# Half masks with their own signal, a last unit summed by rows, and earlier output stores in a graph-attention kernel

**Trace summary.** One profiled execution on the slowest core, in us unless ns is written; L12 is line 12 of the kernel. 1 busy time (PEld: TensorE's weight loads), 2 busy tenths in 40 slices (PEclk: granted clock), 3 DMA queues, 4 the chain that ended last, 5 costly groups with the idle time before them and its releaser, 6 DMA issues.

```text
span 177.6 us, 2953 instructions
## 1 busy us (share of the span) xinstructions
PE 153.0 (86%) x992; PEld 126.3 (71%) x992; DVE 121.2 (68%) x348; ACT 83.7 (47%) x249; POOL 10.5 (6%) x32
## 2 busy tenths in 40 slices
PE   0629959997859999899989999998789999899982
PEld 0327717766446757567667999997789989789972
DVE  0995695938999944988968836672595395573852
ACT  2568894999569134122336333345034354323421
POOL 2101701000050010000000000000000000000000
PEclk9999988999999999999999999999999999999999
DMA  6999999999999999999999999999999999999567
GB/s 156 400 430 430 419 443 424 428 435 421 428 428 439 415 421 426 443 417 428 423 421 430 423 422 423 423 428 416 429 429 426 420 411 423 426 417 412 216 238 244
DMA packets 8947, 71.64 MB, mean 403 GB/s; under 512 B 994, under 2 KB 1763, under 8 KB 3811
## 3 DMA queue, kind: packets, MB, share of 16 engines
q1 hardware_dynamic: 8352, 71.18, 96.1%
q10 hardware_dynamic: 578, 0.26, 0.6%
HBM read 69.34 MB, written 2.10 MB: 402 GB/s over the span
## 4 chain that ended last, share of the span: by engine, by line
DMA 69%; DVE 13%; PE 8%; issue 4%; SPq 2%; ACT 2%; DVEq 0%; ACTq 0%
DMA ring<-adj 69%; DVE mask L610 7%; PE bank L998 7%; DVE features L632 1%; DVE weighted L843 1%; ACT mask L520 1%; DVE mask L618 1%; PE bank L1075 1%; ACT weighted L434 1%; SPq L331 1%; DVE high_bits L711 1%; DVE sums_T L737 1%; PE bank L1132 1%; DVE x_sb L903 0%; SPq L337 0%
## 5 line engine op out<-in xcount | busy, mean ns | idle before, releaser
L610 DVE TENSOR_SCALAR mask<-ring 128x1536 fp32r<-128x1536 int32 (+2 forms) x69 | 63.9, 943 | 39.1 <-DMA ring<-adj 36.2
L998 PE MATMUL bank<-features,mask 128*128 128x258 f32 x512 | 66.0, 286 | 3.8 <-DVE mask L610 3.4
L998 PEld LDWEIGHTS bank<-features,mask 128*128 128x128 f32 x512 | 62.7, 189 | 5.9 <-DVE mask L610 5.2
L520 ACT ACTIVATE mask<-ring,half_steep 128x512 fp32r<-128x512 int32 x41 | 27.8, 719 | 58.6 <-DMA ring<-adj 58.5
L971 PE MATMUL bank<-mask,features 128*128 128x512 f32 x128 | 39.2, 431 | 10.1 <-DVE mask L610 5.4
L971 PEld LDWEIGHTS bank<-mask,features 128*128 128x128 f32 x128 | 24.2, 201 | 22.7 <-DVE mask L610 10.0
L976 PE MATMUL bank<-mask,features 128*128 128x512 f32 x128 | 36.1, 405 | 0.0
L976 PEld LDWEIGHTS bank<-mask,features 128*128 128x128 f32 x128 | 25.3, 197 | 6.1
L434 ACT ACTIVATE weighted<-relu,w_over_std 128x128 f32<-128x128 f32 x32 | 10.1, 391 | 4.4 <-DVE w_over_std L703 4.3
L1031 PE MATMUL bank<-mask,w_cols 128*32 128x512 bf16 x128 | 9.4, 414 | 2.2 <-ACT lines L493 2.2
L445 ACT ACTIVATE relu<-x_sb,neg_mean 128x128 f32<-128x128 f32 x32 | 9.8, 388 | 3.1 <-DVE neg_mean L641 3.1
(11 more groups left out here) (99 smaller groups left out, 94.4 us busy)
## 6 DMA issues: line engine op xcount, KB each, us to landing
ring<-adj SPq DMA_DIRECT2D x15, 2048.0 KB, 17.5
ring<-adj SPq DMA_DIRECT2D x15, 1536.0 KB, 13.3
ring<-adj SPq DMA_DIRECT2D x9, 1024.0 KB, 14.3
out<-x_sb SPq DMA_DIRECT2D x7, 256.0 KB, 2.8
ring<-adj SPq DMA_DIRECT2D x2, 768.0 KB, 11.7
x_sb<-x SPq DMA_DIRECT2D x1, 1024.0 KB, 20.2
ring<-adj SPq DMA_DIRECT2D x4, 256.0 KB, 17.1
x_sb<-x SPq DMA_DIRECT2D x2, 256.0 KB, 3.7
```

The costliest lines, as they stand in the source:

```text
L520: nc.scalar.activation(mask[:, n % MASKS, cols - part:cols], ring[:, n // 2 % RING, begin + cols - part:begin + cols], ACT.Sigmoid, bias=h ...
L610: nc.vector.tensor_scalar(mask[:, n % MASKS, 0:cols], ring[:, n // 2 % RING, begin:begin + cols], 0.0, None, ALU.is_gt).then_inc(masks_rea ...
L998: last = nc.tensor.matmul(bank[:, BANKS[g][b], 0:WIDE], mask[:, n % MASKS, at:at + P], features[:, t, :, :].rearrange("p h d -> p (h d)"), ...
```

**Starting point.**

| | before |
|---|---|
| time, median of 3 runs | 179.71 us |
| the profiled execution's own time | 179.5 us |
| its span | 177.6 us |
| TensorE matmul busy | 153.0 us (86%) |
| VectorE busy | 121.2 us (68%) |
| ScalarE busy | 83.7 us (47%) |
| HBM traffic over the span | 402 GB/s |
| chain that ended last: loads of the adjacency | 69% of the span |

**Reference program.**

```python
h = jnp.maximum(_layernorm(x, axis=-1), 0.0)
H = h @ W_fc + b_fc
scores = (H @ w_att[:d])[:, None] + (H @ w_att[d:])[None, :] + b_att
scores = jnp.where(A > 0, scores, -1e9)
alpha = softmax(scores, axis=1)
out = x + alpha @ H
```

**Modification.** Three things. The masks of units 64 and 65, the first two of the last group, are made in two instructions, and TensorE waits for the first half alone before the first two column tiles; unit 65 also becomes a shared unit, so that ScalarE makes its last 512 columns. The last unit (71) is summed with the row tile as the outer loop and the column tile as the inner one. SyncE no longer waits for the last load before it issues the output stores; each is issued when its rows are finished.

```diff
+    HALVED = [FIRST[LAST_GROUP], FIRST[LAST_GROUP] + 1]
...
-    SHARED = [n for n, u in enumerate(UNITS) if 20 <= n < LAST and n - FIRST[u[0]] >= (4 if u[0] < 3 else 2)]
+    SHARED = [n for n, u in enumerate(UNITS) if 20 <= n < LAST and n - FIRST[u[0]] >= (4 if u[0] < 3 else 1)]
...
                 sp.dma_start(ring[:, LAST_PAIR % RING, cols], last_pair[:, cols]).then_inc(last_landed[i], 16)
-
-            sp.wait_ge(last_landed[PARTS - 1], 16)
             for k in range(BLOCKS):
                 sp.wait_ge(results_ready, k + 1)
...
                 mask_free(dve, n)
-                nc.vector.tensor_scalar(mask[:, n % MASKS, 0:cols], ring[:, n // 2 % RING, begin:begin + cols], 0.0, None,
+                half = 0
+                if n in HALVED:
+                    half = 2 * PART
+                    nc.vector.tensor_scalar(mask[:, n % MASKS, 0:half], ring[:, n // 2 % RING, begin:begin + half], 0.0, None,
+                                            ALU.is_gt).then_inc(half_masks_ready, 1)
+                nc.vector.tensor_scalar(mask[:, n % MASKS, half:cols], ring[:, n // 2 % RING, begin + half:begin + cols], 0.0, None,
                                         ALU.is_gt).then_inc(masks_ready, 1)
...
             def by_tiles(n):
                 g, _, step = UNITS[n]
-                masks_of(n)
+                if n in HALVED:
+                    pe.wait_ge(half_masks_ready, HALVED.index(n) + 1)
+                else:
+                    masks_of(n)
                 for i in range(step):
+                    if n in HALVED and i == 2:
+                        masks_of(n)
                     for b in range(GROUPS[g][1]):
                         last = row_sum_of(n, i, b)
                 last.then_inc(units_done, 1)
...
             by_tiles(LAST - 1)
-            for i in range(PARTS):
-                pe.wait_ge(last_masks_ready, i + 1)
-                for b in range(LAST_TILES):
+
+            for b in range(LAST_TILES):
+                for i in range(PARTS):
+                    if b == 0:
+                        pe.wait_ge(last_masks_ready, i + 1)
                     row_sum_of(LAST, i, b)
```

More of the change, by code:

```diff
@@ L240, in gnn_kernel @@
         masks_ready = sem("masks_ready")
+        half_masks_ready = sem("half_masks_ready")
         shares_ready = sem("shares_ready")
```

**Effect.**

| | before | changed |
|---|---|---|
| time, median of 7 runs | 179.63 us | 178.89 us |
| the profiled execution's own time | 179.5 us | 178.92 us |
| its span | 177.6 us | 177.1 us |

What follows compares the result with a forecast made beforehand. Two limits alternate: VectorE holds TensorE back where the last group begins, then a chain of small dependent steps ends the kernel. Gains 0.05 + 0.25 + 0.3 = 0.6 us from 179.7 give 179.1 us; range 178.3 to 179.9 us.

Steps and rivals of the forecast that it cites:

- The halved masks: Start of the last group: first two units start some 0.6 us earlier, 0.1 us left at VectorE's restart, half lost: 0.05 us.
- The last unit summed by rows: After the last matmuls: only the last row's chain remains, products at about 172.9 instead of 173.2, 0.25 us gained.
- The store issue: Kernel's end: 1.25 MB queued ahead fills idle transfer engines at 168 to 170, last four small stores gain 0.3 us, an estimate.
- The way to slower: Early stores served between the last loads delay the last units' masks by 3.6 us: about 182.5 us; slower by over 2%, 0.03.

**Why the prediction was right.**

The forecast was 179.1 us, as a sum of three gains of 0.05, 0.25 and 0.3 us; measured were 178.89 us against 179.63 us, 0.7 us faster. The range, 178.3 to 179.9 us, was wide enough to hold the unchanged kernel too, so it is the terms that tell whether the mechanism was right: the first gave nothing, the other two were real, the row order twice as large as forecast, and these two are not independent. The main cause of the gain is that the last four small output stores no longer meet full transfer engines, and that with those out of the way the end follows the last result, which the row order brings 0.5 us earlier. With the store issue moved alone the kernel went from 179.74 to 179.29 us, with the row order alone it stayed at 179.76 us, and with both it went to 178.76 us.

- The halved masks, forecast at 0.05 us: nothing measurable. Alone they gave 179.77 us against 179.74 us, ratio 0.9990 with an interval of 0.9974 to 1.0005. The forecast was that TensorE starts the first two units some 0.6 us earlier, that 0.1 us of it is left when it restarts behind VectorE, and that half of that is lost at the pace of the loads. With the later loads taken out the first two units start 0.5 us earlier, the restart comes 0.20 us earlier, and all of it is lost, not half. The 32 matmuls of those two units took 4.34 us instead of 4.17 us, with a wait inside them for a mask whose load had just landed.
- The last unit summed by rows, forecast to bring the last results, which end at 174.9, 0.25 us earlier: this is the term that was mis-sized. The first of the last results came 0.50 us earlier, counted from the start of the last 32 matmuls (5.49 instead of 5.99 us). The last row's copy started at 4.16 us after them (172.30 - 168.14), 0.30 us later than the first row's before (171.66 - 167.80 = 3.86), as forecast. From there it was shorter in three places: copy to transpose took 0.64 us instead of 0.71, the transpose to the first product 0.17 us instead of 0.79 (one transpose stood ahead of the product and not four), and the first product to its result 0.52 us instead of 0.63. The forecast had the second of these (a product right behind its transpose) but not the others: it put the products at 172.9, where they came at 172.77 (173.11 less the 0.34 us by which the loads of this profile are later), and had no gain between product and result.
- The store issue, forecast at 0.3 us, called an estimate: 0.45 us with this part alone, with an interval of 0.2 to 0.8 us, so the size is not shown to be wrong. The mechanism was as forecast. The large stores filled the stretch that had been idle (DMA share 1.02 instead of 0.07 at 168 to 170 us), and the small ones landed in 1.6 us instead of 1.9 to 2.0 us. The 1.25 MB it counted is five of the seven large stores, issued by 162.43; the other two followed at 166.6 and 170.6, and the small stores still met a DMA share of only 0.14 (172 to 174 us).
- Adding the terms was the step that was taken for granted. They are not independent: the row order was worth 0.00 us with the large stores still in front and 0.53 us with the stores early (179.29 against 178.76 us). With the large stores left out, it was worth 0.40 us in kernels that keep SyncE's wait for the last load and 0.38 us in kernels that don't. With the row order alone the results came as early as in the changed kernel, but the small stores took 2.2 and 2.4 us to land. That the sum came near is luck in part: both parts were in the change, and terms that were too small made up for one that came to nothing.
- The way to slower, that the early stores are served between the last loads and bring 182.5 us, didn't happen. The last mask made from a load starts 20.0 us after the mask that VectorE makes near 149 us in both kernels (169.34 - 149.38 = 19.96 before, 169.65 - 149.73 = 19.92 after). The first four large stores, issued from 152.8 us on, took 10.0 to 15.6 us to land. That fits stores that wait behind the loads, but not strictly as a whole: the sixteen increments of the last load came from 166.08 to 169.63, and the first sixteen of the semaphore that all stores share from 166.68 to 168.39, so the engines that were done with the loads began on the stores while one was still 1.3 us behind. The Trainium skill, "DMA: Bandwidth & Descriptors", section "Queues, rings and completion order", says that each transfer engine consumes the descriptors of one ring in order and takes turns between the rows of different queues packet by packet. By that rule a store waits on each engine behind the loads queued there before it, and ScalarE's small stores share the engines with SyncE's backlog; the traces agree, with 1.9 and 2.2 us to landing for ScalarE's stores beside a backlog and 1.6 us beside an empty queue.

One thing is not separated. The edit that moves the stores also removes a wait of SyncE for the last load. In kernels without the large stores, where that wait stands directly ahead of the small stores, it cost 0.82 and 0.84 us by itself (179.67 against 178.85 us, 180.07 against 179.23 us). In the kernel before, the mark of it is missing (the last store is issued 0.03 us after its result, not 0.34 us), and put back behind the large stores of the changed kernel it cost nothing (178.73 us). So the 0.45 us is put down to the full engines; no run had late large stores without the wait, so this rests on the landings and not on a run of its own. That the late stores, and not the wait, made the row order worthless is shown more directly: with the wait kept and the large stores left out it was worth 0.40 us.

**What to carry to other kernels.**

Look at what stands in the transfer queues when the last, small stores are issued: here a result that came 0.5 us earlier was worth nothing as long as the engines were full there, and finished output put behind the last loads in the same queue cost them nothing. Test parts of a change for the end of a kernel together as well as alone, since one can be worth 0.0 us or 0.5 us depending on the other. In a chain of short steps after the last matmul, order the matmuls so that only one row's chain is left, and count the steps that then have one item ahead of them and not four.

**What was not expected of the hardware.**

- Issuing a store behind the last loads held SyncE: the first four large stores took 1.76 to 3.07 us each to issue in the changed kernel (median 2.1 us), where the last of the seven, with little ahead of it, took 0.33 us. The transfers queued ahead are not the whole reason: the four loads issued just before, also 256 KB each, took 0.42 to 0.44 us to issue although they landed only 17 us later. Why stores are held and loads aren't is open. It harmed nothing here, since SyncE had nothing else to do until the small stores. The lines of the trace:

```profile
L365 SPq DMA_DIRECT2D out<-x_sb x4: 1757/2114/3071, 152.8 to 160.3; - x4
...
DMA to landing us min/median/max: 10.0/12.2/15.6
```

- A wait of SyncE for the last load, met about 5 us before, with only two small stores behind it, made the kernel 0.82 and 0.84 us slower in two pairs. SyncE's last store was issued 0.3 us later than without it (0.34 us instead of 0.02 to 0.03 us after its result) and took 2.1 and 2.3 us to land instead of 1.6 us. Most of the late landing is that of a single increment: all but one of the small stores' increments had come by 177.07 and 176.60, and the last came at 177.55 and 177.27, where without the wait the last two are 0.01 to 0.02 us apart. Both kernels that have the bare wait show the same, neither without it does, and the cause stays open.
- A load's landing can hang on one transfer engine. In both kernels fifteen of the last load's sixteen increments had come by 168.07 and 168.36, and the sixteenth came at 169.32 and 169.63, 1.3 us later. Meanwhile, in the kernel before, the DMA share from 168 to 170 us was 0.07, about one engine of sixteen. All that waits for the last load waits for that one.
